# Reordering the first block's z tiles, silus, weight split and GpSimd casts in a fused Mamba, attention and experts kernel

**Profile.** How to read it: one execution, slowest core, us unless ns; L and a number is a source line. 1 busy time by engine, 2 the same in 40 slices (tenths; PEclk the granted TensorE clock), 3 DMA queues, 4 the chain that set the end, 5 groups by cost and what they waited for, 6 DMA issues and landing times. The chain is left out here.

```text
span 495.7 us, 9086 instructions; the slowest of 8 cores (490.9 to 495.7 us)
## 1 busy us (share of the span) xinstructions
PE 454.8 (92%) x3184; PEld 330.7 (67%) x3184; DVE 339.2 (68%) x721; ACT 248.6 (50%) x588; POOL 217.6 (44%) x253
## 2 busy tenths in 40 slices
PE   5898869779999889998989889989999999999996
PEld 2756647456777657776667568765677767676774
DVE  2795768984798976978874755456666675757533
ACT  3347535366366375563863433314545555556653
POOL 5230516833347515556564755223413444445430
PEclk9799979796899988998966979979999999999998
DMA  8900000000000000000000000031102222322100
GB/s 228 300 9 13 2 0 2 1 0 1 0 2 2 0 0 1 3 0 2 0 1 1 1 1 0 3 114 36 52 15 65 65 66 65 98 65 65 34 3 21
DMA packets 7790, 16.54 MB, mean 33 GB/s; under 512 B 1217, under 2 KB 4162, under 8 KB 7618
## 3 DMA queue, kind: packets, MB, share of 16 engines
q1 hardware_dynamic: 7600, 15.93, 10.6%
q10 hardware_dynamic: 146, 0.03, 0.0%
HBM read 15.70 MB, written 0.26 MB: 32 GB/s over the span
## 5 line engine op out<-in xcount | busy, mean ns | idle before, releaser
L1907 DVE TENSOR_REDUCE part_max<-psum 128x1 f32<-128x512 f32 (+1 forms) x80 | 49.3, 633 | 30.9 <-PE psum L1635 23.3
L1797 ACT ACTIVATE probs<-psum 128x512 f32<-128x512 f32 (+1 forms) x80 | 44.3, 553 | 47.6 <-PE psum L1660 27.4
L1570 POOL TENSOR_TENSOR ex_lo<-ex_raw,ex_hi 128x768 fp32r<-128x768 f32 x22 | 40.9, 1860 | 47.1 <-ACT ex_hi L1769 47.1
L837 DVE SCALAR_TENSOR_TENSOR conv<-pre,small,conv 128x512 f32<-128x512 f32 x60 | 53.4, 945 | 0.1
L501 POOL TENSOR_TENSOR scan<-scan,decay 128x512 f32<-128x512 f32 x16 | 31.3, 1955 | 42.4 <-DVE scan L918 42.4
L1270 PEld LDWEIGHTS psum<-scan 128*128 128x128 f32 x256 | 36.5, 220 | 9.4 <-issue 9.4
L687 ACT ACTIVATE yT_hi<-psum 128x512 fp32r<-128x512 f32 x16 | 9.5, 595 | 58.2 <-PE psum L1281 58.2
L102 PE MATMUL psum<-stage 128*128 128x512 f32 (+1 forms) x80 | 35.9, 449 | 3.0 <-DVE stage L813 3.0
L1270 PE MATMUL psum<-scan 128*128 128x64 f32 x256 | 35.4, 300 | 0.0
L1674 PE MATMUL psum<-probs,values 128*32 128x128 f32 (+3 forms) x768 | 35.0, 256 | 0.0
L1587 POOL TENSOR_TENSOR h_lo<-gated,h_hi 128x256 fp32r<-128x256 f32 x22 | 16.2, 735 | 38.2 <-ACT h_hi L1845 38.2
(11 more groups left out here) (297 smaller groups left out, 1354.2 us busy)
## 6 DMA issues: line engine op xcount, KB each, us to landing
ex_raw<-in_experts SPq DMA_DIRECT2D x22, 384.0 KB, 3.1
scan<-in_factors SPq DMA_DIRECT2D x1, 2048.0 KB, 15.4
x<-in_u SPq DMA_DIRECT2D x3, 512.0 KB, 16.3
xc<-in_w_xbc SPq DMA_DIRECT2D x1, 640.0 KB, 8.5
zs<-in_w_zdt SPq DMA_DIRECT2D x1, 520.0 KB, 7.3
x<-in_u SPq DMA_DIRECT2D x2, 256.0 KB, 3.1
k_parts<-in_w_out SPq DMA_DIRECT2D x1, 512.0 KB, 18.2
k_parts<-in_w_own SPq DMA_DIRECT2D x1, 274.0 KB, 6.5
```

Source lines behind the costliest of these rows:

```text
L837: nc.vector.scalar_tensor_tensor(conv[:, n, :], pre[:, n, w:w + BLK], conv_w[:, n, w:w + 1], conv[:, n, :], ALU.mult, ALU.add).then_inc(co ...
L1570: nc.gpsimd.tensor_tensor(w_lo[:, e % WRING, :], w_raw[:, e % RAWS, :], w_hi[:, e % WRING, :].bitcast(F32), ALU.subtract).then_inc(w_lo_re ...
L1797: nc.scalar.activation(probs[:, n % PRING, 0:w], psum[:, B_S + n % 2, 0:w], ACT.Exp, scale=float(DH) ** -0.5).then_inc(prob_ready, 1)
L1907: nc.vector.tensor_reduce(part_max[:, p % 2, sp % SPH, first // BANK:first // BANK + 1], psum[:, MAX_BANKS[u], 0:w], AX, ALU.max).then_inc ...
```

**Old kernel.**

| what | value |
|---|---|
| median of 3 runs | 497.85 us (497.65 to 498.36) |
| profiled execution | 497.39 us |
| span of its slowest core | 495.7 us |
| TensorE busy | 454.8 us, 92% |
| VectorE busy | 339.2 us, 68% |
| ScalarE busy | 248.6 us, 50% |
| GpSimd busy | 217.6 us, 44% |
| mean granted clock of TensorE, slowest core | 0.922 |

**Computes.**

```python
xn = layernorm(x)                                # x: 2048 x 256, float32
zxbcdt = xn @ W_in.T                             # z 512, xBC 640, dt 8
xBC = silu(conv4(xBC))                           # causal, 4 taps
y = chunked_ssd(x_, softplus(dt), A, B, C)       # state scan
y = (y + x_ * D) * silu(z)
y = y * rsqrt(mean(y * y) + eps) * norm_w
x = x + y @ W_out.T + einsum(xn, factors) / sqrt(8) + bias
xn = layernorm(x)
x = x + attention(xn) + experts(xn)              # 16 heads, 16 experts, top 4
```

**Change tried.** In the preparation, TensorE makes the mix tiles and the front of chunk 0 before z tiles 0 and 1 and the segments of chunk 1. ScalarE does the silus of block 0 and the skip of chunk 0 before it takes the z tiles. z tiles 2 and 3 go into the first place of iteration 0, ahead of the transposes of block 1. The scaling of the output weights (`wo_raw`) and their split into `wo_hi` and `wo_lo` go into iteration 0, in front of `chunk_rows(1)` on VectorE. The rounding of `w_proj` (`pw_hi`) goes ahead of the loop. GpSimd's casts of masks and own weights are done in iteration 0 in place of 1.

```diff
--- before.py
+++ after.py
@@ -237,7 +237,7 @@
     if place == 2 and 0 <= c - 3 < NC:
         out.append(("kv", c - 3, 0))
 
-    out += {(0, 1): block_slots(1)["tr"], (0, 2): block_slots(1)["mix"]}.get((c, place), [])
+    out += {(0, 1): block_slots(0)["z"][2:] + block_slots(1)["tr"], (0, 2): block_slots(1)["mix"]}.get((c, place), [])
     if c < NC and b < NB:
         s = block_slots(b)
         out += {(0, 1): s["ch"][:1], (0, 2): s["ch"][1:2], (0, 3): s["ch"][2:3], (1, 1): s["cum"] + s["ch"][3:4], (1, 2): s["ch"][4:],
@@ -255,7 +255,7 @@
 
 def first_slots():
     s = block_slots(0)
-    return s["tr"] + s["dt"] + s["ch"][:3] + s["cum"] + s["ch"][3:] + s["z"][:2] + s["mix"] + s["z"][2:]
+    return s["tr"] + s["dt"] + s["ch"][:3] + s["cum"] + s["ch"][3:] + s["mix"] + s["z"][:2]
 
 
 RING = [*first_slots(), *(x for c in range(LAST_STEP) for place in PLACES for x in slots(c, place))]
@@ -566,7 +566,7 @@
                     nc.gpsimd.tensor_tensor(q_parts[3], q2, cs, ALU.mult).then_inc(q_pool, 1)
                     pool.wait_ge(q_pool, 1)
                     nc.gpsimd.tensor_tensor(q_rot[:, :, DH // 2:DH], q_parts[2], q_parts[3], ALU.add).then_inc(q_pool, 1)
-                if c == 1:
+                if c == 0:
 
                     pool.wait_ge(phase2_in, 16 * 5)
                     step_over(pool, pool_passed)
@@ -726,31 +726,32 @@
             nc.scalar.activation(mix_hi[:, :, D:MIXW], zdt_hi[:, :, DI:ZDT].bitcast(F32), ACT.Copy)
             nc.scalar.activation(mix_hi[:, :, 0:D], psum[:, B_YO, :].rearrange("p (k n) -> p k n", k=KD), ACT.Copy, scale=float(RANK) ** -0.5).then_inc(mix_hi_ready, 1)
             segment_exp(0, 1)
+            for k in range(XT):
+                conv_silu(0, k)
+            skip(0)
             taken(slots_0["z"][:1])
             segment_exp(1, 0)
             taken(slots_0["z"][1:2])
             segment_exp(1, 1)
-            for k in range(XT):
-                conv_silu(0, k)
-            skip(0)
-            taken(slots_0["z"][2:])
+            act.wait_ge(pw_in, 16)
+            nc.scalar.activation(pw_hi[:], pw_raw, ACT.Copy).then_inc(w_hi_ready, 1)
             for c in range(LAST_STEP):
                 b, j = c // CH + 1, c % CH
                 if 0 <= c - 1 < NC:
                     y_high(c - 1)
                 if c == 0:
+                    taken(block_slots(0)["z"][2:])
                     for q in range(HALVES):
                         high_parts(1, q)
-                taken(slots(c, 1))
+                    act.wait_ge(wo_scaled, 1)
+                    nc.scalar.activation(wo_hi[:], wo_raw, ACT.Copy).then_inc(w_hi_ready, 1)
+                    taken(block_slots(1)["ch"][:1])
+                else:
+                    taken(slots(c, 1))
                 if c + 2 < NC:
                     segment_exp(c + 2, 0)
                 if c + 1 < NC:
                     skip(c + 1)
-                if c == 0:
-                    act.wait_ge(pw_in, 16)
-                    nc.scalar.activation(pw_hi[:], pw_raw, ACT.Copy).then_inc(w_hi_ready, 1)
-                    act.wait_ge(wo_scaled, 1)
-                    nc.scalar.activation(wo_hi[:], wo_raw, ACT.Copy).then_inc(w_hi_ready, 1)
                 if c == NC - 1:
                     query_high()
                 if c == 0:
@@ -1030,18 +1031,14 @@
             nc.vector.scalar_tensor_tensor(mix_lo[:, :, 0:D], psum[:, B_YO, :].rearrange("p (k n) -> p k n", k=KD), float(RANK) ** -0.5,
                                            mix_hi[:, :, 0:D].bitcast(F32), ALU.mult, ALU.subtract).then_inc(out_lo_ready, 1)
             dve.wait_ge(rstd_first, 4)
+            mixed_rows(0, 0)
             first_norm(1)
-            z_silu(0, 0)
-            mixed_rows(0, 0)
-            z_silu(0, 1)
             for t in range(1, CH):
                 mixed_rows(0, t)
             chunk_rows(0)
             chunk_weights(0)
-            dve.wait_ge(wo_in, 16)
-            nc.vector.tensor_tensor(wo_raw, wo_raw, norm_w[:].unsqueeze(2).broadcast_to([P, KI, D]), ALU.mult).then_inc(wo_scaled, 1)
-            z_silu(0, 2)
-            z_silu(0, 3)
+            z_silu(0, 0)
+            z_silu(0, 1)
             for c in range(LAST_STEP):
                 b, j = c // CH + 1, c % CH
 
@@ -1061,8 +1058,14 @@
                     dve.wait_ge(rope_done, NB // OT)
                     nc.vector.tensor_copy(*key_stack(kst, s, 0, 1)).then_inc(stack_dve, 1)
                 if c == 0:
+                    z_silu(0, 2)
+                    dve.wait_ge(wo_in, 16)
+                    nc.vector.tensor_tensor(wo_raw, wo_raw, norm_w[:].unsqueeze(2).broadcast_to([P, KI, D]), ALU.mult).then_inc(wo_scaled, 1)
+                    z_silu(0, 3)
                     for q in range(HALVES):
                         low_parts(1, q)
+                    dve.wait_ge(w_hi_ready, 4)
+                    nc.vector.tensor_tensor(wo_lo[:], wo_raw, wo_hi[:].bitcast(F32), ALU.subtract).then_inc(out_lo_ready, 1)
                 if c + 1 < NC:
                     chunk_rows(c + 1)
                 if c + 1 < NC:
@@ -1072,10 +1075,8 @@
                         mixed_rows(b + 1, t)
                     dt_size(b + 1)
                 if c == 0:
-                    dve.wait_ge(w_hi_ready, 4)
-                    nc.vector.tensor_tensor(wo_lo[:], wo_raw, wo_hi[:].bitcast(F32), ALU.subtract).then_inc(out_lo_ready, 1)
+                    mixed_rows(1, 0)
                     nc.vector.tensor_tensor(pw_lo[:], pw_raw, pw_hi[:].bitcast(F32), ALU.subtract).then_inc(out_lo_ready, 1)
-                    mixed_rows(1, 0)
                     first_stats(2)
                     mixed_rows(1, 1)
                     first_stats(3)
@@ -1323,15 +1324,13 @@
             segments(0, 0)
             factor_sum(range(6, RANK))
             segments(0, 1)
+            for slot in first["mix"]:
+                ring(slot)
+            chunk_front(0)
             ring(first["z"][0])
             segments(1, 0)
             ring(first["z"][1])
             segments(1, 1)
-            for slot in first["mix"]:
-                ring(slot)
-            chunk_front(0)
-            for slot in first["z"][2:]:
-                ring(slot)
             for c in range(LAST_STEP):
                 if c < NC:
                     chunk_back(c)
```

**Forecast.** VectorE was taken to bound the end of iteration 1's first taps, gaining about 1.0 us there, plus 2.1 from the casts and 0.6 of clock: 497.85 - 3.7 = 494.2 us, range 491.8 to 497.2.

**After the run.** New time over old: 1.009, so slower.

The changed kernel takes 502.69 us in the median of 12 runs (500.13 to 520.36), the kernel before 498.22 us in the same sessions (497.44 to 500.59). The ratio is 1.009, with a 95% interval of 1.0069 to 1.0111: slower by about 4.5 us, where 494.2 us was forecast.

What follows compares the result with a forecast made beforehand.

Steps and rivals of the forecast that it cites:

- the 4.2 us wait for a ring bank: TensorE's wait for block 1's mix tiles, whose bank VectorE frees after subtracting the output weights' high half; forecast to shrink to about 1 us.
- TensorE waits 1.5 us more for the low parts of block 1: Iteration 0: the 2.07 us scaling of the output weights moves to where VectorE's next steps are the transposed block 1.
- 1.5 us of waiting for an exponential ahead of the last segment: Preparation: chunk 1's segment should wait about 1.5 us for an exponential that now comes after the skips.
- 2.1 us off VectorE's taps from moving the casts: Iteration 1: four of six taps lie beside GpSimd's casts, 0.53 us each; 2.1 us also come off the 3.4 us wait.
- The forecast's zero for the casts in iteration 0: Iteration 0: the casts lie beside PSUM reads, statistics and small operations, where the prediction charged nothing.
- 2 us of half-clock work and 0.6 us more come back: Around the 4.2 us wait: 2 us of half-clock work return; a shorter idle stretch also spares about 0.6 us of clock.
- the later stages shift as they are: Later stages of the kernel: claimed to shift as they are, with no gain or loss of their own in the sum.
- The forecast of 3.7 us: Total gain for the whole kernel: 1.0 + 2.1 + 0.6 us, from 497.85 to 494.2 us.
- The rival that the forecast named for the slower side: Iteration 0: VectorE pile-up, TensorE over 5 us more at 1.2 GHz, casts slowing VectorE; about 499.5 us, slower chance 0.09.

**Why the prediction was wrong.**

The main cause of the measured +0.9% is TensorE's clock from the preparation on. The new order takes the z tiles and segments out from ahead of the mix tiles, so TensorE stands idle for 1.5 to 2.2 us until VectorE has the low half of the mixed weights. Then the granted clock falls: a mean of 0.72 over 38 to 62 us on the slowest core, where it was 1.00 up to 60 us. When the second chunk has its state product, the mean core is 3.5 us behind the kernel before (81.2 against 77.7 us). Eight products without use put into that idle stretch took the ratio from 1.009 to 0.9964, about 6.3 us, and no other instruction was touched. The order of the preparation alone measured 1.0146, the rest of the change alone 0.9954.

That the clock is what costs, and not the 1.5 us of waiting, is seen on two cores of one execution. The 16 small products of chunk 0 started at 53.98 and 53.86 us and took 3.35 us at the low clock against 1.89 at the high one. The Trainium skill ("TensorE: Matmul & The Clock Gate", What's actually happening) describes the low rate as the default, from which activity releases the engine; the falls after the idle stretches of 1.5 to 2.2 us agree.

Point by point:

- **Forecast: the 4.2 us wait for a ring bank shrinks to about 1.** It did: 0.5 us, and 0.4 for the tile behind.
- **Forecast: TensorE waits 1.5 us more for the low parts of block 1, behind the scaling of the output weights.** It didn't: 1.7 us as before. Two z tiles now stand ahead of the transposes, and the scaling took 1.22 us at its new place, not 2.07. The old duration had been taken beside GpSimd's products.
- **Forecast: 1.5 us of waiting for an exponential ahead of the last segment.** It measured 1.5 us on the slowest core, 1.1 to 1.8 over all. A table load of 1.28 us and the skips stand ahead of it on ScalarE.
- **Forecast: 2.1 us off VectorE's taps from moving the casts.** With the casts moved alone six taps took 5.62 us in place of 7.23, so 1.6 us, and the wait behind them fell from 3.4 to 1.8. The mechanism was right, the size a little high, because the forecast spread the loss evenly: 0.53 us for each of the six. In the kernel before two taps lay beside GpSimd's other product, of 2.5 us, and took 1.53 us each, and they stay slow. The four beside the casts took 0.88, 0.74, 1.12 and 1.82 us, where a tap alone takes 0.74: 1.6 us in all. The forecast's zero for the casts in iteration 0 holds for the whole change only. With the casts moved alone they lay beside the subtraction for the output weights, which took 2.08 us in place of 1.22, and the 4.2 us wait became 5.0 or 5.1. The Trainium skill ("SBUF — State Buffer", Who interferes with whom) says that a VectorE instruction with two SBUF inputs contends with a GpSimd instruction that reads SBUF. The taps are of that kind, and the trace agrees: 1.53 us for a tap beside that product, 0.74 alone, and where a tap kept its 0.74 us beside the cast of `wq_hi`, that cast took 1.12 us in place of 0.64.
- **Forecast: 2 us of half-clock work and 0.6 us more come back.** This is the step that failed: the clock stood in the forecast as a gain only. The fall at 62 to 76 us did go away on the slowest core, 0.76 to 1.00. But two falls came up earlier. The wait for the exponential had been priced at its own length, with nothing for the clock behind it, and the wait for the mixed weights was not seen at all: in the old order it lay hidden behind about 4.5 us of z tiles and segments, so no row of waits had it.
- **Forecast: the later stages shift as they are.** They don't, and this is the second failed step. In medians over the runs, the mean core, 3.5 us behind at the second chunk, ends slower by 1 to 2 us only (496.2 us against 494.6 and 495.0 in the later sessions); the slowest by some 4 to 5 (501.1 against 496.3 and 497.2). Before, seven of eight cores had a mean clock of 0.76 between 62 and 76 us, and seven had 0.81 to 0.83 between 100 and 140; after, the cores have 0.88 to 1.00 and 0.79 or 0.87 there. With the casts moved alone the mean core gained 3.1 us and the time nothing: the ratio was 1.0005. The forecast of 3.7 us was in effect a forecast for the mean core, and the metric is the slowest of eight.

The rival that the forecast named for the slower side, work piling up on VectorE in iteration 0 until TensorE stands over 5 us, gave 499.5 us, on the side of the measured 502.7, but by a mechanism that isn't there: TensorE's wait for those low parts is 1.7 us as before, and with those moves alone the kernel took 496.89 us against 499.05.

Left open: where the 6.3 us of the eight products arise, as 1.5 of them are there when the second chunk has its state product and the rest come later; why cores with one program drift into different clock patterns once the order changes, and how much of the slowest core's time that is. With products in both idle stretches the mean core was the fastest of all, 490.3 us, and the ratio still 1.000.

**What to carry to other kernels.**

Before work is moved away from in front of an instruction, look at when that instruction's operands are ready: a wait that is hidden has no row, and appears with the move. Price a new idle stretch of TensorE with the slower work behind it, not with its own length; here filling an idle stretch of 1.5 to 2.2 us gave back about 6.3. On eight cores look at the spans of all of them: a gain of the mean core counts only if the slowest has it too.

**What the runs showed of the hardware.**

- In the changed kernel TensorE stands idle for 1.5 to 2.2 us ahead of the mix tiles, and on all eight cores the granted clock then falls to 1.2 GHz, within 3 us after the idle stretch. With eight products in that stretch no core falls before 50 us. Idle stretches of 1.4 us (for the silus) and 1.7 us (for block 1's low parts) passed at 1.00 in the kernel before, and with the new order of the preparation alone two cores passed 1.5 us ahead of the same mix tiles at 1.00. Idle length alone doesn't tell them apart.
- GpSimd and VectorE slow each other in both directions: the cast of `wq_hi` takes 1.12 us beside the taps and 0.64 us away from them, a tap 1.53 us beside GpSimd's product and 0.74 alone, and the subtraction for the output weights 2.08 us beside the casts and 1.22 without them.
- Cores that run the same program in one execution can end 11.3 us apart: with the casts moved alone, cores 6 and 7 had spans of 485.9 and 497.2 us, and mean clocks of 0.96 and 0.74 between 100 and 140 us, with 0.83 for both in the kernel before.
